# A sparse block moved one unit forward, and a last stage split over four engines, in an attention and mixture-of-experts kernel

**Trace summary.** How to read it: one execution, slowest core, us unless ns; L and a number is a source line. 1 busy time by engine, 2 the same in 40 slices (tenths; PEclk the granted TensorE clock), 3 DMA queues, 4 the chain that set the end, 5 groups by cost and what they waited for, 6 DMA issues and landing times.

```text
span 145.5 us, 2957 instructions
## 1 busy us (share of the span) xinstructions
PE 124.7 (86%) x1053; PEld 96.5 (66%) x1053; DVE 107.5 (74%) x234; ACT 89.2 (61%) x167; POOL 92.8 (64%) x132
## 2 busy tenths in 40 slices
PE   6689688769999998999989999999999999997400
PEld 2247557648787777877758888888878778784200
DVE  1458986979999757729895499998976847668372
ACT  4236235423353478649976969787879787792160
POOL 8647999996797784270093778778977575573000
PEclk9969999999999999999999999999999999999955
DMA  3995001443233322112002133346101010000724
GB/s 91 264 349 176 0 7 74 147 144 113 61 103 90 97 81 68 36 36 77 0 0 72 36 54 43 61 47 48 6 0 36 19 37 18 8 9 0 219 70 144
DMA packets 15773, 10.69 MB, mean 73 GB/s; under 512 B 1440, under 2 KB 14368, under 8 KB 15760
## 3 DMA queue, kind: packets, MB, share of 16 engines
q1 hardware_dynamic: 13392, 8.14, 18.8%
q0 software_dynamic: 1024, 1.49, 6.7%
q10 hardware_dynamic: 1344, 0.89, 2.2%
HBM read 7.39 MB, written 3.74 MB: 76 GB/s over the span
## 4 chain that ended last, share of the span: by engine, by line
PE 48%; DVE 16%; POOL 16%; issue 4%; ACT 2%; DMA 2%; ACTq 0%; DVEq 0%
PE bank L1021 7%; PE score L1021 7%; PE bank L1023 7%; PE bank L1022 6%; PE score L1022 6%; PE score L1023 6%; POOL w_lo L470 4%; PE bank L1260 4%; DVE shifted L762 3%; DVE h_lo L804 2%; POOL xrow L485 2%; POOL w_hi L467 2%; DMA shifted<-mixed_rows 2%; DVE mx L751 2%; POOL Xb L445 2%
## 5 line engine op out<-in xcount | busy, mean ns | idle before, releaser
L804 DVE TENSOR_TENSOR h_lo<-score,h_hi 128x512 fp32r<-128x512 f32 x48 | 32.4, 687 | 9.7 <-ACT h_hi L621 9.0
L614 ACT ACTIVATE score<-score,pb 128x512 f32<-128x512 f32 x48 | 31.6, 661 | 9.8 <-PE score L1023 8.6
L600 ACT ACTIVATE probs<-bank 128x512 f32<-128x512 f32 x24 | 13.5, 596 | 22.9 <-PE bank L1092 22.9
L621 ACT ACTIVATE h_hi<-score 128x512 fp32r<-128x512 f32 x40 | 24.0, 599 | 1.3
L470 POOL TENSOR_TENSOR w_lo<-w_raw,w_hi 128x512 fp32r<-128x512 f32 x16 | 20.5, 1283 | 1.3
L541 POOL DMA_INDIRECT mixed_rows<-xn,row_of x16 | 15.9, 991 | 8.4 <-issue 4.4
L1021 PE MATMUL bank<-h_hi,w_lo 128*128 128x512 f32 x48 | 19.3, 403 | 1.8 <-DVE h_lo L804 1.8
L1023 PE MATMUL bank<-h_hi,w_hi 128*128 128x512 f32 x48 | 18.9, 394 | 0.0
L1022 PE MATMUL bank<-h_lo,w_hi 128*128 128x512 f32 x48 | 18.8, 391 | 0.0
L1092 PE MATMUL bank<-cst,shifted 128*128 128x128 f32 x96 | 13.5, 277 | 0.7 <-ACT probs L600 0.7
L1021 PE MATMUL score<-x_hi,w_lo 128*128 128x512 f32 x32 | 13.8, 430 | 0.0
(11 more groups left out here) (160 smaller groups left out, 261.2 us busy)
## 6 DMA issues: line engine op xcount, KB each, us to landing
w_raw<-in_w SPq DMA_DIRECT2D x16, 256.0 KB, 2.9
x_rows<-xrow SPq DMA_DIRECT2D x17, 64.0 KB, 1.6
mixed_rows<-y_sb SPq DMA_DIRECT2D x4, 256.0 KB, 5.3
X<-in_x SPq DMA_DIRECT2D x2, 256.0 KB, 4.3
shifted<-mixed_rows SPq DMA_DIRECT2D x2, 256.0 KB, 2.9
shifted<-mixed_rows ACTq DMA_DIRECT2D x2, 256.0 KB, 3.2
out<-X SPq DMA_DIRECT2D x2, 256.0 KB, 2.3
mixed_rows<-xn,row_of POOLq DMA_INDIRECT x16, 2.2
```

Of the source, the lines that this page charges most:

```text
L600: nc.scalar.activation(probs[:, t % 2, j * QUAD * P:(j + 1) * QUAD * P], turned_bank[u % 2][:], ACT.Exp, scale=SCALE).then_inc(exp_done, 1)
L614: nc.scalar.activation(score[:, r, :], score[:, r, :], ACT.Gelu, bias=B("b1")[:, at:at + 1]).then_inc(gelu_done, 1)
L621: nc.scalar.activation(h_hi[:, r, :], score[:, r, :], ACT.Copy).then_inc(h_hi_done, 1)
L804: nc.vector.tensor_tensor(h_lo[:, r, :], score[:, r, :], h_hi[:, r, :].bitcast(f32), ALU.subtract).then_inc(h_done, 1)
```

**Old kernel.**

| what | value |
|---|---|
| time, median of three | 147.04 us |
| the profiled execution: its time; its span | 147.27; 145.5 us |
| busy: TensorE, VectorE, ScalarE, GpSimd | 124.7, 107.5, 89.2, 92.8 us |
| TensorE idle from 60 us on, waiting for h_lo | 1.8 us in two waits |
| issue to landing: one fetch (X<-x_rows) | 2.8 us |
| issue to landing: one scatter into mixed_rows | 2.2 us |
| issue to landing: half of a reload by SyncE; a store | 2.9; 2.3 us |
| GpSimd L485, subtract and multiply, 128x128 | 806 ns |
| granted TensorE clock, in 40 slices of the span | 9 tenths in all but slice 4 (6) and the last two (5) |

**Computes.**

```python
# x: (2, 512, 128) f32, ctx: (2, 77, 128); 16 heads of 8; 8 experts, hidden 512, top 2
x = x + xattn(layernorm(x), ctx)              # softmax over the 77 keys, projection Wo
xt = layernorm(x).reshape(1024, 128)
logits = xt @ Wg; gates = softmax(logits)     # two best experts of each token, w1 + w2 = 1
# each expert keeps at most C = 512 choices, first choices ahead of second ones
h  = gelu(xe @ W1[e] + b1[e]);  ye = h @ W2[e] + b2[e]
out = x + ye[idx1, pos1] * (w1 * keep1) + ye[idx2, pos2] * (w2 * keep2)
```

**Patch.** The order becomes five dense units, four sparse, three dense; the inversion of the routing and its reading move one step earlier, and so do the transposes of the first results. SyncE issues all four reloads as soon as the scatters have landed; GpSimd multiplies the rows of the first choice by their gates, ScalarE those of the second, and VectorE adds both with plain additions. These additions stand ahead of the last dense unit's result, which is copied out, transposed and accumulated in two pieces of 256 columns, and stored in two pieces. The high part of the last step's h is written by ScalarE and no longer by VectorE.

```diff
-FIRST_UNITS = [(e, h) for h in range(HALVES) for e in range(3)]
+FIRST_UNITS = [(0, 0), (1, 0), (2, 0), (0, 1), (1, 1)]
 SPARSE_EXPERTS = [3, 4, 5, 6]
-LAST_UNITS = [(7, h) for h in range(HALVES)]
+LAST_UNITS = [(2, 1), (7, 0), (7, 1)]
...
-        CHOICE_AT, SECOND_AT, SPOTS_AT, CHUNKS_AT, ROWS_AT, ROOT_AT, GATES_AT, KEPT_AT = 5, 6, 7, 8, 12, 13, 16, 17
-        TANH_AT, SQUARE_AT, PLACE_AT, INVERT_AT = 11, 15, 6, 10
+        CHOICE_AT, SECOND_AT, SPOTS_AT, CHUNKS_AT, ROWS_AT, ROOT_AT, GATES_AT, KEPT_AT = 5, 6, 7, 8, 11, 13, 16, 17
+        TANH_AT, SQUARE_AT, PLACE_AT, INVERT_AT = 11, 15, 6, 9
...
-        TURN_AT = {max(KEPT_AT - 1 + 2 * m, HCH * (m + 1)): m for m in range(UNITS - 1)}
+        TURN_AT = {max(KEPT_AT - 2 + 2 * m, HCH * (m + 1)): m for m in range(UNITS - 1)}
         COMBINE_AT = {min(n + 2, STEPS - 1): m for n, m in TURN_AT.items()}
+        OUT_TILES = [(0, HT), (HT, HT + 2), (HT + 2, TILES)]
...
@block.sync
-                sp.dma_start(mixed[:, 0, tt, :], mixed_v[0, :, tt, :]).then_inc(mixed_loaded[h], 16)
-            for h in range(HALVES):
-                tt = slice(h * HT, (h + 1) * HT)
-                sp.wait_ge(out_half, h + 1)
-                sp.dma_start(out_v[:, tt, :], X1[:, tt, :]).then_inc(stored, 16)
+                for c in range(TOP_K):
+                    sp.dma_start(mixed[:, c, tt, :], mixed_v[c, :, tt, :]).then_inc(mixed_loaded[c][h], 16)
+            for n, (a, b) in enumerate(OUT_TILES):
+                sp.wait_ge(out_ready, n + 1)
+                sp.dma_start(out_v[:, a:b, :], X1[:, a:b, :]).then_inc(stored, 16)
...
@block.gpsimd
+            pool.wait_ge(gates_done, 1)
+            for h in range(HALVES):
+                pool.wait_ge(mixed_loaded[0][h], 16)
+                for t in range(h * HT, (h + 1) * HT):
+                    last = nc.gpsimd.tensor_scalar(mixed[:, 0, t, :], mixed[:, 0, t, :], gate_of[:, 0, t:t + 1], 1.0,
+                                                   ALU.mult, ALU.mult)
+                last.then_inc(mixed_pool_gated, 1)
...
@block.scalar
-                if c == DVE_HIGH and n >= HCH * DVE_HIGHS_FROM:
+                if c == DVE_HIGH and HCH * DVE_HIGHS_FROM <= n < STEPS - 1:
                     return
...
-            copy_out(UNITS - 1)
-            for i in range(SPARSE):
-                act.wait_ge(mixed_done[i], 16 * SLOT_CHUNKS)
-            for h in range(HALVES):
-                tt = slice(h * HT, (h + 1) * HT)
-                act.dma_start(mixed[:, 1, tt, :], mixed_v[1, :, tt, :]).then_inc(mixed_loaded[h], 16)
             act.wait_ge(gates_done, 1)
             for h in range(HALVES):
-                act.wait_ge(mixed_loaded[h], 16 * TOP_K)
+                act.wait_ge(mixed_loaded[1][h], 16)
                 for t in range(h * HT, (h + 1) * HT):
                     last = nc.scalar.activation(mixed[:, 1, t, :], mixed[:, 1, t, :], ACT.Copy,
                                                 scale=gate_of[:, 1, t:t + 1])
                 last.then_inc(mixed_gated, 1)
+            act.wait_ge(down_done, STEPS)
+            act.wait_ge(y_turned, UNITS - Y_RING)
+            for a in range(0, HALF, PIECE):
+                m, e = UNITS - 1, expert_of(UNITS - 1)
+                nc.scalar.activation(y_sb[:, m % Y_RING, a:a + PIECE], y_bank[m % 2][:, a:a + PIECE], ACT.Identity,
+                                     bias=B("b2")[:, e:e + 1]).then_inc(y_out, 1)
...
@block.vector
             def add_mixed(h):
-                dve.wait_ge(gates_done, 1)
-                dve.wait_ge(mixed_loaded[h], 16 * TOP_K)
-                dve.wait_ge(y_used, UNITS - HALVES + h + 1)
-                for t in range(h * HT, (h + 1) * HT):
-                    last = nc.vector.scalar_tensor_tensor(
-                        out=X1[:, t, :], in0=mixed[:, 0, t, :], scalar=gate_of[:, 0, t:t + 1],
-                        in1=X1[:, t, :], op0=ALU.mult, op1=ALU.add)
-                last.then_inc(mixed_first, 1)
+                tt = slice(h * HT, (h + 1) * HT)
+                dve.wait_ge(y_used, UNITS - 1)
+                dve.wait_ge(mixed_pool_gated, h + 1)
+                nc.vector.tensor_tensor(X1[:, tt, :], X1[:, tt, :], mixed[:, 0, tt, :], ALU.add)\
+                    .then_inc(mixed_first, 1)
                 dve.wait_ge(mixed_first, h + 1)
                 dve.wait_ge(mixed_gated, h + 1)
-                tt = slice(h * HT, (h + 1) * HT)
-                nc.vector.tensor_tensor(X1[:, tt, :], X1[:, tt, :], mixed[:, 1, tt, :], ALU.add).then_inc(out_half, 1)
+                nc.vector.tensor_tensor(X1[:, tt, :], X1[:, tt, :], mixed[:, 1, tt, :], ALU.add)\
+                    .then_inc((out_ready, mixed_added)[h], 1)
+
+            def combine_last():
+                m = UNITS - 1
+                dve.wait_ge(mixed_added, 1)
+                turned_y = [b.rearrange("p (t e) -> p t e", e=EMB) for b in (y_turn_bank, xe_bank)]
+                for j in range(HT):
+                    t = half_of(m) * HT + j
+                    at = t * EXPERTS + expert_of(m)
+                    dve.wait_ge(y_turned, m + 1 + j // 2)
+                    last = nc.vector.scalar_tensor_tensor(
+                        out=X1[:, t, :], in0=turned_y[j // 2][:, j % 2, :], scalar=gate[:, at:at + 1],
+                        in1=X1[:, t, :], op0=ALU.mult, op1=ALU.add)
+                    if j % 2 == 1:
+                        last.then_inc(out_ready, 1)
...
-                if n % HCH == DVE_HIGH and n >= HCH * DVE_HIGHS_FROM:
+                if n % HCH == DVE_HIGH and HCH * DVE_HIGHS_FROM <= n < STEPS - 1:
...
-            combine(UNITS - 1)
             for h in range(HALVES):
                 add_mixed(h)
+            combine_last()
...
@block.tensor
-            turn_y(UNITS - 1)
+            for n, b in enumerate((y_turn_bank, xe_bank)):
+                pe.wait_ge(y_out, UNITS + n)
+                if n == 0:
+                    pe.wait_ge(y_used, UNITS - 1)
+                for j in range(2):
+                    a = n * PIECE + j * P
+                    last = turn(b[:, j * P:(j + 1) * P], y_sb[:, (UNITS - 1) % Y_RING, a:a + P], ident)
+                last.then_inc(y_turned, 1)
```

More of the change, by code:

```diff
@@ L236, in xattn_moe @@
             "xe_turned xe_hi_done xe_done y_out y_turned y_used")
-        mixed_gated, mixed_first, out_half, stored = sems("mixed_gated mixed_first out_half stored")
+        mixed_gated, mixed_pool_gated, mixed_first, mixed_added, out_ready, stored = sems(
+            "mixed_gated mixed_pool_gated mixed_first mixed_added out_ready stored")
         mixed_done = sems(" ".join(f"mixed_done{i}" for i in range(SPARSE)))
-        mixed_loaded = sems("mixed_loaded0 mixed_loaded1")
+        mixed_loaded = [sems("mixed_loaded00 mixed_loaded01"), sems("mixed_loaded10 mixed_loaded11")]
         x_rows = nc.dram_tensor("x_rows", (ROWS + P, EMB), f32, kind="Internal").ap()
@@ L376, in _ @@
                 tt = slice(h * HT, (h + 1) * HT)
-                sp.dma_start(mixed[:, 0, tt, :], mixed_v[0, :, tt, :]).then_inc(mixed_loaded[h], 16)
-            for h in range(HALVES):
-                tt = slice(h * HT, (h + 1) * HT)
-                sp.wait_ge(out_half, h + 1)
-                sp.dma_start(out_v[:, tt, :], X1[:, tt, :]).then_inc(stored, 16)
-            sp.wait_ge(stored, 16 * HALVES)
+                for c in range(TOP_K):
[3 more added lines that the diff above has]
+                sp.dma_start(out_v[:, a:b, :], X1[:, a:b, :]).then_inc(stored, 16)
+            sp.wait_ge(stored, 16 * len(OUT_TILES))
         @block.gpsimd
```

**Predicted.** TensorE was taken to bound the kernel until its last product, near 136.9 us (135.66 - 0.65 + 1.9), then a serial tail; VectorE would end near 139.8 instead of 142.75, 3.0 us less: 144.0 us, range 142.5 to 145.6.

**Outcome.** The kernel now needs 0.71% more time.

| | before | after |
|---|---|---|
| median of six runs each | 146.98 us | 148.39 us |
| lowest to highest | 146.76 to 147.16 | 146.80 to 149.06 |
| the profiled execution: its time; its span | 147.27; 145.5 us | 146.80; 144.6 us |

The ratio is 1.0071, with a 95% interval of 1.0041 to 1.0100: slower by 0.7%; it counts the fast executions alone and leaves out the one at 149.06 us. The profiled execution of the changed kernel was its quickest, with a mean granted clock of 0.995; the other five took 148.05 to 149.06 us at 0.969 to 0.980. So its trace shows only a part of what the change costs.

The account below looks back on a forecast made before the run.

Parts of the forecast that it names:

- The end: After TensorE's last product near 136.9 us: multiplications overlap the last unit, so VectorE ends near 139.8 instead of 142.75 us.
- the last high part of h: Before the last product: ScalarE no longer waits behind VectorE's accumulation, removing about 0.65 of 1.17 us of TensorE idling.
- The scatters: Before the reload: GpSimd sends sixteen at 1.29 us almost without pause from about 107.5, so the reload starts near 129.5.
- GpSimd's eight products: Multiplications of reloaded rows during the last unit: about 0.45 us each; at 0.81 us each the kernel would take 145.3.
- The wait for the first fetched rows: Mid-kernel, behind step 14 ending near 83.3: rows arrive at 84.8, so TensorE waits about 1.5 us.
- its last term: Fourth fetch issued at about 82.0 us; its rows were to land 2.8 us later, at 84.8.
- The wait for the low part: Mid-kernel, after the fetched rows: TensorE waits perhaps 0.5 us more for the low part, queued behind a combine.
- The clock: Mid-kernel wait drops TensorE's clock, some 5 us at half speed: about 147.5 us; slower had 0.05, same 0.03.

**Why the prediction was wrong.**

144.0 us was forecast, with a gain of 3.0; the kernel took 148.2 to 148.4 and was 0.7% slower. The cause of the measured outcome is the middle of the kernel, not its end. Moving the sparse units forward made TensorE, which has no slack there, run into gathered rows that were not there yet (one wait of 2.24 us) and into a queue on VectorE (three waits). By its end that put TensorE's products 4.6 us behind, where 1.9 had been forecast, and the first of these waits also lowered its clock in most executions, for another 1.5 us. Together that took a little more than the end gave.

- **The end was forecast rightly.** The forecast was that, with the reload and the multiplications by the gates under the last unit, VectorE would end 2.9 us after TensorE's last product; measured were 2.83, against 7.09 before. Letting ScalarE write the last high part of h was to give 0.65 us and gave 0.7. The scatters ended later than forecast: GpSimd was to send almost without pause, but waited 2.04, 1.02 and 1.27 us for results, so that the reload began at 132.05 and not near 129.5. That cost nothing: VectorE went from its last low part (137.81) to its last accumulation with no wait in between. GpSimd's eight products took 3.4 us (1.41 and 1.98), near the 0.45 us each that were assumed.

- **The wait for the first fetched rows was seen but taken as 1.5 us; it was 2.24.** The step that failed is its last term, 2.8 us from the fourth fetch's issue to its landing. That is the median of eight fetches, which took 2.5 to 3.8. The fourth itself, the last that the transpose waits for, took 3.6 in the kernel before, and 3.6 again in the changed one (issued at 81.99, its rows used at 85.64). The number needed was in the trace that the forecast was made from.

- **The wait for the low part was taken as 0.5 us, once; it came three times.** The gathered rows are split into a high and a low part, and the first product of a sparse unit waits for both. An accumulation of the dense results follows two steps after its transpose, and moving these transposes by one step put accumulations on the odd steps 17, 21 and 25, where VectorE also makes the low parts of the fetched rows. In VectorE's order 1.1 us of accumulation then stands ahead of the low part for which TensorE waits. The trace lists 0.46 to 0.47 us for each wait. It costs more than that: in unbroken stretches products start 0.23 us apart while each is listed with 0.40 (82.77, 83.00), so every interruption costs some 0.17 us beyond its entry, an estimate of 0.6 us for each wait. The trace names other releasers for these waits (a weight part of GpSimd, the issuing), but with the transposes put back on even steps all three disappear, and that is worth 2.23 us (147.02 against 144.79, both with TensorE kept busy in the wait for the rows).

- **The clock was named as a way to end slower, at about 147.5 us, and given little chance (0.08 for the same time and slower together). It is the usual case.** With only the accumulations moved back to even steps, one trace shows it: TensorE idled for 2.33 us, and within a microsecond after it the granted clock was 0.50 (1.2 GHz instead of 2.4) for a little over 3 us; nine products took 3.73 us that take 2.25 at the full clock. Of 16 executions of the changed kernel 13 took 147.9 to 149.1 us, and three 146.6 to 146.8. With nine products of constants in that wait, which do nothing but keep TensorE busy, the median fell by 1.13 us to 147.02 and no step moved. With the transpose one step later, two shorter waits instead of the long one, all executions stayed between 145.95 and 147.09. The Trainium skill, "TensorE: Matmul & The Clock Gate", section "The HAM clock gate", gives this gate two levels, says that idleness brings the lower one, and that the moment at which the clock rises varies from run to run of the same kernel. The trace agrees on the two levels, with 0.50 and 1.00 in whole stretches; for a fall in the middle of a kernel the variation shows here in the times alone, 13 executions against three. In the changed kernel itself the fall was not seen directly, since both of its profiles are of executions that took 146.6 to 146.8 us. That 147.5 lies near the outcome is luck: 5 us spent at half speed, as it was reckoned, lose 2.5 us and would give 146.5, and the 1.5 us measured would have left the forecast at 145.5, inside its range.

- **The sum.** TensorE ended its last product at 139.53 us instead of the 136.9 that was forecast (135.66 before). Of the 4.6 us by which it had fallen behind, where the forecast had put 1.9 (its two terms, 1.5 and 0.5, make 2.0), the rows and the low parts are all but about 0.3, with the 0.17 us of each interruption counted. Against the kernel before, the changed one loses these 4.6 us in the middle. It gains 0.7 at the last high part, 4.3 between the last product and VectorE's last result, and 0.5 from there to the end of the span, so that a quick execution has a span 0.9 us shorter (144.6 against 145.5). The fall of the clock, about 1.5 us, makes the usual execution slower. Some 0.4 us more lie outside the span: time and span were about 1.8 us apart before and are 2.2 apart after. They are 2.2 apart with the old order and the new end too, so this comes with the new end; the forecast had "a little" for a third store there, and what it is was not looked into.

- **The new end needs the new order.** With the old order and the new end alone the kernel took 147.70 us (0.46% slower than before): the reload then begins at 133.54 again, with TensorE done at 134.91, and its rows pass through GpSimd, VectorE and the store with nothing to hide behind. With the new order, the even steps and products of constants in the wait it took 144.79 (1.8% faster, median of four), close to the forecast. What that kernel still holds is the wait itself, about 2.2 us; a kernel whose rows come in time was not tried, nor was the new order with the old end.

**What to carry to other kernels.**

Moving a stage forward moves its deadlines with it: list for each input when it lands and when the bottleneck engine will ask for it, and for a join of several DMAs take the landing of the very one that is waited for (3.6 us here), not the median of its group (2.8). Steps in a fixed schedule can collide by parity alone; when a shift by one step puts two jobs of one engine on the same step, look at which of them someone waits for, and put that first. A wait of TensorE in the middle of dense work can cost more than its length: here 2.2 us of waiting were followed, in most executions, by a stretch at half the clock. A few useless products in the wait show at once how much of the loss is clock, and one quick profile does not rule it out when the times of its runs spread.

**What was not expected of the hardware.**

- A single idle stretch of 2.3 us between long stretches of dense products was followed by the lower clock in most executions, by their times, yet not in all of the same kernel (three of 16 escaped). In the kernel before, the granted clock was also low between 8 and 12 us in the profile (0.59, 0.50, 0.50 and 0.70 in the four microseconds), with no loss of time at 62 us against a trace without it (VectorE's low part starts at 62.00 there and at 61.95 in the changed kernel's). So the mean clock of an execution says little until it is known where the clock was low.
- A reload in four pieces on one queue gave GpSimd its first half 3.2 us after the first issue, and its second half 5.3 us after it (132.05, 135.23, 137.35).
- GpSimd's product of 128x128 with a factor per partition took 0.35 us in the first four and 0.50 in the last four (1.41 and 1.98 us), and much the same with the old order (1.41 and 1.92); what made the difference was not isolated.
